# Value projection of four heads at a time, and a new order of the spare PSUM uses, in an attention and expert layer

### What is the reference?

```python
q = (x @ Wq).reshape(B, T, H, D); k = (x @ Wk)...; v = (x @ Wv)...   # B 2, T 1024, H 16, D 64, C 128
q = _rmsnorm(q, q_rms_w); k = _rmsnorm(k, k_rms_w)
gate = softplus(einsum('bthd,hd->bht', k, u_n) / sqrt(D))
bias = -dist * omega_eff[head] * gate[:, :, None, :]                  # causal
attn = softmax(einsum('bihd,bjhd->bhij', q, k) / sqrt(D) + bias)
y = einsum('bhij,bjhd->bihd', attn, v) @ Wproj
out = x + y + experts(xn)     # 32 experts, top 8 of each token, capacity 128
```

### What does the change do?

The values of four heads of a batch (two pairs, 256 columns) are computed in one go: per step two calls of six matmuls of 256 columns in place of two calls of twelve of 128, in steps 0 to 13 and four calls before the loop. The bias columns of two token blocks stand side by side in 128 columns, so a step has four transposes into one bank in place of eight into two. The transposed row maxima go into the gate's bank and are no use of their own. The experts' last matmuls (meo) go from chunk 10 to chunk 8, between the scores of the two heads; the first half's row sums (sum0) from chunk 10 to chunk 4, their normalising on VectorE from chunk 11 to 5. The gate's eight matmuls stay in one row at the end of chunk 8; the gate's bias arithmetic goes from chunk 9 to 10. The values' second buffer lies in what was the bias columns' part of `attn_out_T`, and loads and splits of value weights come every second step.

```diff
...
-PREP = ["k0", "k1", "q0", "q1", "nk0", "nk1", "nq0", "nq1", "gate"]
-PERIOD = [("aug0", 1), ("aug1", 1), ("q0", 2), ("q1", 2), ("sum1", -1), ("mx", 0), ("v0", 1), ("pr0", -1), ("pr1", -1),
-          ("nk0", 2), ("nk1", 2), ("mgu", 0), ("nq0", 2), ("nq1", 2), ("gate", 2), ("v1", 1), ("mrow", 1), ("meo", 0),
-          ("sum0", 0), ("k0", 3), ("k1", 3)]
-ORDER = [(_n, 0) for _n in PREP + ["aug0", "aug1"]] + [(_n, 1) for _n in PREP[:-1]]
-ORDER += [("mrow", 0), ("v0", 0), ("v1", 0), ("gate", 1), ("k0", 2), ("k1", 2)]
+
+PREP = ["k0", "k1", "q0", "q1", "nk0", "nk1", "nq0", "nq1"]
+PERIOD = [("aug", 1), ("q0", 2), ("q1", 2), ("sum1", -1), ("mx", 0), ("va", 0), ("pr0", -1), ("pr1", -1), ("sum0", 0),
+          ("nk0", 2), ("nk1", 2), ("mgu", 0), ("nq0", 2), ("nq1", 2), ("meo", 0), ("gate", 2), ("vb", 0), ("k0", 3),
+          ("k1", 3)]
+USES = {"gate": NPAIR + 1, "va": NPAIR - 2, "vb": NPAIR - 2}
+ORDER = [(_n, 0) for _n in PREP + ["gate", "aug"]] + [(_n, 1) for _n in PREP + ["gate"]]
+ORDER += [("va", -2), ("vb", -2), ("va", -1), ("vb", -1), ("k0", 2), ("k1", 2)]
 for _s in range(NPAIR):
-    ORDER += [(_n, _s + _d) for _n, _d in PERIOD if 0 <= _s + _d < NPAIR]
+    ORDER += [(_n, _s + _d) for _n, _d in PERIOD if 0 <= _s + _d < USES.get(_n, NPAIR)]
 ORDER += [("sum1", NPAIR - 1), ("pr0", NPAIR - 1), ("pr1", NPAIR - 1)] + [("ft", _g) for _g in range(4)]
...
-            def values(p, c):
-
-                if c == 0:
-                    pe.wait_ge(S["wv_hi_ready"], p + 1)
-                    pe.wait_ge(S["wv_lo_ready"], p + 1)
-                o = spare(f"v{c}", p)
-                for j in range(4):
-                    at = batch(p) * T + c * CH + j * P
-                    last = mm3(o[:, j * P:(j + 1) * P], xh[:, at:at + P], xl[:, at:at + P], vh[:, :], vl[:, :])
+            def values(s, h):
+
+                m = s // 2 + 1
+                if s % 2 == 0 and h == 0:
+                    pe.wait_ge(S["wv_hi_ready"], m + 1)
+                    pe.wait_ge(S["wv_lo_ready"], m + 1)
+                o = spare(("va", "vb")[h], s)
+                for j in range(2):
+                    at = batch(2 * m) * T + (4 * (s % 2) + 2 * h + j) * P
+                    last = mm3(o[:, 2 * j * P:2 * (j + 1) * P], xh[:, at:at + P], xl[:, at:at + P], vh[:, :], vl[:, :])
                 last.then_inc(S["spare_ready"], 1)
 
...
-            def gate(p):
-
-                pe.wait_ge(S["qk_ready"], 4 * p + 2)
-                pe.wait_ge(S["u2_ready"], p + 1)
-                o = spare("gate", p)
-                for j in range(TB):
+            def gate(p, blocks):
+
+                if blocks[0] == 0:
+                    pe.wait_ge(S["qk_ready"], 4 * p + 2)
+                    pe.wait_ge(S["u2_ready"], p + 1)
+                    spare("gate", p)
+                o = XB[:, use("gate", p)[0], :]
+                for j in blocks:
                     last = mm(o[:, 2 * j:2 * j + 2], RAW[:, 1, j * P:(j + 1) * P], U2[:, :], start=True, stop=True)
+                if blocks[-1] == TB - 1:
+                    last.then_inc(S["spare_ready"], 1)
+
+            def bias_rows(p):
+
+                pe.wait_ge(S["bias_ready"], p + 1)
+                o = spare("aug", p)
+                for j in range(TB // 2):
+                    last = nc.tensor.transpose(o[:, j * P:(j + 1) * P], R[:, j, :], ident)
                 last.then_inc(S["spare_ready"], 1)
-
-            def bias_rows(p):
-
-                pe.wait_ge(S["bias_ready"], p + 1)
-                for c in range(2):
-                    o = spare(f"aug{c}", p)
-                    for j in range(4):
-                        last = nc.tensor.transpose(o[:, j * P:(j + 1) * P], R[:, 4 * c + j, :], ident)
-                    last.then_inc(S["spare_ready"], 1)
 
...
             def max_row(p):
 
-                o = spare("mrow", p)
                 pe.wait_ge(S["max_ready"], 2 * (p + 1))
-                nc.tensor.transpose(o[0:2 * TB, 0:P], mcol[:, :], ident).then_inc(S["spare_ready"], 1)
+                if p + 1 == NPAIR:
+                    spare("gate", p + 1)
+                o = XB[:, use("gate", p + 1)[0], :]
+                last = nc.tensor.transpose(o[0:2 * TB, P:2 * P], mcol[:, :], ident)
+                last.then_inc(S["spare_ready" if p + 1 == NPAIR else "mrow_psum"], 1)
 
...
-                elif step == 10:
+                elif step == 8:
                     pe.wait_ge(S["h_ready"], s + 1)
...
-            gate(0)
+            gate(0, range(TB))
...
                 max_chunk(0, g)
+            gate(1, range(TB))
             max_row(0)
-            values(0, 0)
-            values(0, 1)
-            gate(1)
+            for k in (-2, -1):
+                values(k, 0)
+                values(k, 1)
             project(2, 1)
...
                     score_chunk(s, 0, i)
                     if len(maxima) == 4:
                         max_chunk(s + 1, maxima[0])
+                    if i == 8:
+                        moe_step(s, i)
                     score_chunk(s, 1, i)
...
                     if i == 2:
                         moe_step(s, i)
-                    if i == 3 and nxt:
-                        values(s + 1, 0)
+                    if i == 3 and prep:
+                        values(s, 0)
                     if i == 4 and s > 0:
                         project_out(s - 1)
+                    if i == 4:
+                        row_sums(s, 0)
                     if i == 5 and prep:
                         head_norm(s + 2, 1)
                     if i == 6:
@@ -604,16 +622,13 @@
                     if i == 7 and prep:
                         head_norm(s + 2, 0)
                     if i == 8 and prep:
-                        gate(s + 2)
+                        gate(s + 2, range(TB))
                     if len(maxima) == 4:
                         max_chunk(s + 1, maxima[3])
                     if i == 9 and nxt:
-                        values(s + 1, 1)
-                    if i == 10 and nxt:
                         max_row(s + 1)
-                    if i == 10:
-                        moe_step(s, i)
-                        row_sums(s, 0)
+                    if i == 9 and prep:
+                        values(s, 1)
...
             def take_bias(p):
 
                 wait(act, S["scores"], 2 * NC * (p - 1))
-                o, free = taken("aug0", p)
+                o, _ = taken("aug", p)
                 for a in range(2):
-                    fn(KM[p % 2][AUG:AUG + 32, a, 0:CH], o[AUG + 32 * a:AUG + 32 * a + 32, :],
-                       ACT.Copy).then_inc(S["bias_rows_0"], 1)
-                act.wait_ge(S["bias_rows_0"], 2 * p + 2)
-                act.sem_inc(free, 1)
+                    rows_of = KM[p % 2][AUG:AUG + 32, a, :].rearrange("r (j e q) -> r e j q", e=2, q=P)
+                    fn(rows_of[:, 0, :, :], o[32 * a:32 * a + 32, :].rearrange("r (j q) -> r j q", q=P), ACT.Copy
+                       ).then_inc(S["bias_rows_0"], 1)
 
             def max_row(p):
 
-                o, free = taken("mrow", p)
+                if p + 1 == NPAIR:
+                    o, _ = taken("gate", p + 1)
+                else:
+                    o = XB[:, use("gate", p + 1)[0], :]
+                    act.wait_ge(S["mrow_psum"], p + 1)
                 wait(act, S["mrow_in"], 16 * p)
-                fn(mrow[:, :], o[0:2 * TB, 0:P], ACT.Copy, scale=-1.0).then_inc(S["mrow_ready"], 1)
+                fn(mrow[:, :], o[0:2 * TB, P:2 * P], ACT.Copy, scale=-1.0).then_inc(S["mrow_ready"], 1)
                 act.wait_ge(S["mrow_ready"], p + 1)
-                act.sem_inc(free, 1)
+                if p + 1 == NPAIR:
+                    act.sem_inc(spare_free[use("gate", p + 1)[0]], 1)
...
+                    if i == 4:
+                        inverse_sums(s, 0)
                     if i == 5 and prep:
                         inverse_rms(s + 2, 1)
                     if i == 6:
@@ -841,14 +862,13 @@
                         round_off(s + 2, 1)
                         inverse_rms(s + 2, 0)
                     if i == 8 and prep:
+                        round_off(s + 2, 0)
+                    if i == 9 and nxt:
+                        max_row(s + 1)
+                    if i == 9 and prep:
                         softplus(s + 2)
-                        round_off(s + 2, 0)
-                    if i == 10 and nxt:
-                        max_row(s + 1)
-                    if i == 10:
-                        inverse_sums(s, 0)
-                    if i == 10 and prep:
-                        split_values(s + 2)
+                    if i == 10 and s % 2 == 1 and s + 3 < NPAIR:
+                        split_values((s + 3) // 2)
...
+                v.tensor_tensor(R4[:, :, :, 17], j3, R4[:, :, :, 16], ALU.subtract).then_inc(S["bias_ready"], 1)
                 dve.wait_ge(S["bias_ready"], p + 1)
+                wait(dve, S["mrow_ready"], p)
                 dve.sem_inc(spare_free[bank], 1)
...
```

(98 more changed lines are left out.)

### What did one profiled run look like?

The page is one execution under the profiler, slowest core; times in us unless marked ns, Lnnn a source line. Parts: engine busy times, 40 slices in busy tenths (PEclk is TensorE's granted clock), DMA queues, the critical chain, the costliest instruction groups (busy, mean ns, idle before and its releaser), DMA issues.

```text
span 847.9 us, 11770 instructions
## 1 busy us (share of the span) xinstructions
PE 776.9 (92%) x3778; PEld 469.2 (55%) x3778; DVE 458.6 (54%) x1249; ACT 452.2 (53%) x909; POOL 397.4 (47%) x266
## 2 busy tenths in 40 slices
PE   2648899999999999999999999999999999999994
PEld 2434656566555656565565655556565656565541
DVE  6664565554637364553737364564747364656412
ACT  2323366555666555555665555565665556554450
POOL 1020247362645546362645546372646447273651
PEclk9856599989999898989999898999999799999996
DMA  5181531708052350707162350808071352617004
GB/s 147 32 194 20 118 73 20 171 1 178 13 130 60 72 119 12 178 1 159 32 132 59 66 125 7 183 1 179 12 154 38 76 114 48 137 21 161 18 6 106
DMA packets 42041, 71.60 MB, mean 84 GB/s; under 512 B 6747, under 2 KB 27995, under 8 KB 41980
## 3 DMA queue, kind: packets, MB, share of 16 engines
q1 hardware_dynamic: 35324, 66.00, 33.9%
q0 software_dynamic: 6144, 4.72, 3.4%
q10 hardware_dynamic: 512, 0.13, 0.1%
HBM read 14.17 MB, written 5.65 MB: 23 GB/s over the span
## 4 chain that ended last, share of the span: by engine, by line
PE 68%; DMA 9%; DVE 9%; SPq 9%; issue 2%; ACT 2%; POOL 0%; DVEq 0%; ACTq 0%; POOLq 0%
PE AV L464 15%; PE SM L431 10%; PE ST L446 8%; PE XB L401 7%; PE ST L447 6%; DMA w_raw<-in_w 6%; SPq L294 4%; PE XB L409 3%; PE XB L473 3%; PE XB L362 3%; SPq L299 3%; SPq L290 2%; PE XB L363 2%; PE XB L364 2%; PE XB L491 2%
## 5 line engine op out<-in xcount | busy, mean ns | idle before, releaser
L1240 POOL TENSOR_TENSOR prob_sums<-prob_sums,probs 128x1024 f32<-128x1024 f32 (+3 forms) x112 | 212.4, 1897 | 150.2 <-ACT probs L758 132.5
L431 PE MATMUL SM<-KM,QM 96*128 96x512 f32 (+3 forms) x384 | 167.5, 442 | 16.9 <-DVE row_max_halves L947 9.7
L758 ACT ACTIVATE probs<-ST 128x512 f32<-128x512 f32 (+3 forms) x320 | 133.1, 461 | 87.7 <-PE ST L452 56.7
L944 DVE CUSTOM_DVE_ANT_0 causal_scores<-SM,causal_of_max 128x128 bf16<-128x128 f32 (+3 forms) x256 | 123.8, 489 | 103.1 <-PE SM L431 95.1
L446 PE MATMUL ST<-cross 128*128 128x512 f32 (+3 forms) x384 | 143.2, 380 | 6.2 <-ACT prob_sums L758 4.5
L464 PE MATMUL AV<-probs,v 128*64 128x512 f32 (+3 forms) x640 | 143.0, 527 | 0.5 <-ACT probs L758 0.5
L431 PEld LDWEIGHTS SM<-KM,QM 96*128 96x128 f32 x384 | 73.2, 192 | 114.3 <-issue 43.3
L447 PE MATMUL ST<-QM,KM 97*128 97x512 f32 (+3 forms) x384 | 133.7, 355 | 0.0
L947 DVE TENSOR_REDUCE row_max_halves<-SM 128x1 f32<-128x512 f32 x128 | 88.3, 690 | 40.0 <-PE SM L431 39.5
L446 PEld LDWEIGHTS ST<-cross 128*128 128x128 f32 x384 | 75.2, 196 | 51.7 <-issue 23.5
L1226 POOL DMA_INDIRECT residual_and_experts<-expert_rows,slot_token_pair x32 | 51.9, 1622 | 80.7 <-DMA residual_and_experts<-expert_rows,slot_token_pair 78.2
(11 more groups left out here) (137 smaller groups left out, 1218.5 us busy)
## 6 DMA issues: line engine op xcount, KB each, us to landing
cross<-qk_hi SPq DMA_DIRECT2D x64, 256.0 KB
cross<-qk_lo SPq DMA_DIRECT2D x64, 256.0 KB, 6.7
KM<-qk_hi SPq DMA_DIRECT2D x32, 256.0 KB, 3.8
QM<-qk_hi SPq DMA_DIRECT2D x32, 256.0 KB, 4.6
w_gate_up<-in_gup SPq DMA_DIRECT2D x16, 192.0 KB, 6.2
w_raw<-in_w SPq DMA_DIRECT2D x16, 128.0 KB, 7.3
w_down<-in_dwn SPq DMA_DIRECT2D x16, 96.0 KB, 6.7
token_table<-attn_out_T SPq DMA_DIRECT2D x1, 1280.0 KB, 5.7
```

What stands on the lines that cost most here:

```text
L431: mm(SM[:, g % 2, 0:w], QM[b][0:MROW, a, ib * P:(ib + 1) * P], KM[b][0:MROW, a, j0:j0 + w], start=True, stop=True).then_inc(S["max_scores" ...
L758: fn(probs(s, i)[:, a, :], ST[:, a, 0:w], ACT.Exp).then_inc(S["probs_ready"], 1)
L944: v.tensor_tensor_reduce(biased[:, g % 2, 0:w], SM[:, g % 2, 0:w], causal[:, CH - w:CH], 1.0, NEG, ALU.add, ALU.max, o).then_inc(S["max_ta ...
L1240: g_.tensor_tensor(sums, sums, probs(s, i), ALU.add).then_inc(S["sums_added"], 1)
```

### What were the times without the change?

| | before |
|---|---|
| median of 3 runs | 847.35 us (844.93 to 850.13) |
| profiled execution: its own time, span | 849.96 us, 847.9 us |
| TensorE busy, matmuls | 776.9 us (92%), 3778 |
| VectorE, ScalarE, GpSimd busy | 458.6, 452.2, 397.4 us |
| mean granted TensorE clock | 0.923 of full speed |
| chain that ended last, TensorE's share | 68% |
| 285 to 330 us, one step: TensorE busy of 45 us, granted clock | 44.36 us, 0.96 |
| 375 to 420 us, one step: the same | 44.54 us, 0.89 |
| 420 to 465 us, one step: the same | 43.72 us, 1.00 |
| VectorE's first add of a projection out (L965), step at 404 us | 404.69 to 405.38 us |
| last row of the two projections out on TensorE (L508), next matmul | 403.63 to 405.51 us, 404.95 us |

### What was predicted before the run?

The prediction took TensorE to bound the loop through its work, waits and clock. It summed 27 us off (values, transposes) and 29 us on (bank wait, row sums, value calls), plus 2 us, and forecast 850 us, range 830 to 872.

### Faster or slower?

The edit cost 1.7% of the run time.

The changed kernel takes 860.62 us, the median of 4 runs (857.36 to 863.55); the kernel before took 846.14 us in its runs up to then. The ratio is 1.0167, with a 95% interval of 1.0101 to 1.0232: slower by about 1.7%. The profiled executions stand closer together than the medians, 855.6 us of span after and 847.9 us before.

The account below looks back on a forecast made before the run.

Parts of the forecast that it names:

- the likeliest case: Whole kernel: a time within 1% of the kernel before, chance 0.38, against 0.28 for faster and 0.34 for slower.
- The wait itself: Chunk 8, early meo: TensorE idles 1.6 us for the queries' first-half bank in each of 14 steps, 22 us.
- the clock as a doubt of either sign: Behind the gate: the new wait may make clock falls more frequent, fuller value matmuls work the other way; no size summed.
- the strongest way to slower: Every step: the clock falls for some 10 us, another 1.5 us per step, and the time ends at 872 us.
- The saving on the values: Value calls: twelve matmuls of 0.12 us replace twenty-four of 0.11 us, 1.2 us per step, about 19 us off.
- The saving on the transposes: Bias columns: four transposes of 0.14 us less per step, 8 us off in all.
- forecast's 27 us: Loop: the sum taken away, 19 us from the value matmuls and 8 us from the transposes.
- the sentence that the loop follows TensorE's work: Whole loop: TensorE is busy nearly all of every step, so time follows its work, its waits and its clock.
- The row sums' wait: Early row sums: they wait for the first projection out's bank, free 0.4 us after TensorE is through, 6 us in all.
- two more value calls ahead of the loop: Before the loop: two more value calls cost about 1 us.
- the fuller value matmuls behind the gate: Behind the gate: fuller value matmuls work against the clock's fall to 0.50; no size given.

### Why was the prediction right, and where its sum was not?

The forecast was 850 us, in a range of 830 to 872 us; 860.6 us was measured, slower by 1.7%. The range held; the likeliest case, a change within 1%, did not come.

**The main cause.** The change puts the experts' last matmuls behind the queries' first norm half in the same PSUM bank, and in TensorE's program ahead of the point where VectorE has read that half. TensorE stands idle there for 1.59 us in each of 14 steps, and in most of them its clock falls behind the idle time. With those matmuls moved a few places later, to the end of the same chunk, where the bank is already free, and nothing else altered, the kernel took 815.6 us: 45 us less than the changed kernel and 3.5% less than the one before. The early place alone, put into the kernel before (with VectorE's reading of the result moved along), raised it from 844.6 to 900.4 us. This one wait turns a gain of 3.5% into a loss of 1.7%.

**The wait itself: right.** The forecast read it from two rows of the trace before, the place where TensorE would come to the bank (419.68 us) and the end of the first half's scaling (421.3 us): 1.6 us, 22 us in all. The trace after has 1.58 or 1.59 us in all 14 steps.

**Its price through the clock: the term that was mis-sized.** The forecast put 22 us of idle time into the sum and left the clock as a doubt of either sign, with 1.5 us per step as the strongest way to slower. Taking the wait away raised the mean granted clock from 150 to 750 us from 0.96 to 0.99 (of 2.4 GHz), which is 18 us of TensorE's time; putting it into the kernel before lowered it from 0.95 to 0.92, again 18 us (the clock is given to 0.01, so either is good to a few us). The length of a step bears it out: from the second to the thirteenth, a step takes 47.5 us with the wait and 44.3 us without it in the changed kernel, 50.7 us and 47.5 us in the kernel before. So the wait cost 3.1 to 3.2 us per step, about twice its length: the idle time, and matmuls at 1.2 GHz behind it. By the Trainium skill's page "TensorE: Matmul & The Clock Gate", section "A second HAM failure mode: psum-queue depth-cycling", another kernel, in bf16 with matmuls of 512 columns, which cycles through PSUM banks, leaves TensorE idle for moments between groups of matmuls, often enough that its clock swings between the two levels. The trace here agrees in most steps: an idle 1.59 us for a bank, and products with the values of 1.51 us in place of 1.08 us some 6 us later. In three of the 13 steps behind the first the same wait was followed by no fall, and in the kernel before the clock falls in most steps with no such wait (0.50 from 376 to 380 us): the wait makes it fall more, and isn't its only cause.

**The saving on the values: half right.** That 256 columns cost 0.12 us where 128 cost 0.11 us was right. But the forecast took all 1.2 us per step as gained, and only the second call of each step gained its part, about 0.6 us. In the first, in chunk 3, TensorE now waits 1.05 us for a row maximum of VectorE in place of 0.43 us, and the distance from the gathered rows to the projection out stays at 5.90 us (5.89 before).

**The saving on the transposes: wrong.** Four transposes fewer were to give 8 us. The chunk behind them starts no earlier, since ScalarE's exponentials of the chunk before aren't through: 0.44 us of waiting that was not there, and 7.70 us between the marks as before (7.71). With those transposes and the first value call issued twice, 1.17 us more work per step, the kernel took 863.4 us, 2.8 us more than without, and the waits shrank instead; a step at full clock grew by 0.1 us. So about 16 of the forecast's 27 us were never on the path. The step that failed is the sentence that the loop follows TensorE's work because TensorE is busy nearly all the time: in these two places another engine set the pace as soon as TensorE had less to do.

**The row sums' wait: there, but made up behind it.** The early row sums were to wait 0.4 us per step for VectorE to give free the bank of the first projection out. They do: they start 1.87 us behind the projections (408.57 to 410.44 us), where the next matmul of the kernel before came 1.32 us behind them, and VectorE's add that frees the bank runs up to 410.32 us:

```profile
409.63 0.69 DVE L988 TENSOR_TENSOR attn_out_T<-XB,attn_out_T 128x512 f32<-128x512 f32 x1 [0.17 <-PE XB L521]
```

But the whole stretch that gained them is only 0.88 us longer, and four such matmuls take 1.0 us wherever they stand, so the 6 us of the forecast's sum did not show. Its 1 us for two more value calls ahead of the loop was too much as well: they are 24 matmuls 0.12 us apart in place of 24 matmuls 0.11 us apart.

**The clock against the kernel before.** In the profiled pair the loop's clock did not get worse, 0.95 before and 0.96 after. Something in the change lifts it, and the wait takes most of that away: without the wait it is 0.99. The forecast named the fuller value matmuls behind the gate, but put no number on them; whether it is they, is open. The other candidate, which no run separates, is the experts' last matmuls, which stand right ahead of the gate in the kernel without the wait. With late matmuls of the experts and the second value call in halves of 128 columns again the kernel took 829.1 us (820.0 to 833.4), and its profiled execution (832.9 us) had 0.97, which does not settle it.

**The first step, not in the forecast.** It took 43.0 us before and 55.6 us after, and TensorE comes to it 4.7 us earlier: 8 us lost, which is the whole difference between the two profiled spans. TensorE waits 5.17 us there for the first gathered rows, which land at 113.9 us, no earlier than before (113.3 us). The DMA engines are full until 112 us in both traces (busy share 0.97 and 1.08 from 108 to 112 us, 0.13 and 0.17 in the four us behind). The clock is at 0.5 to 0.6 for some 8 us behind that wait and for about as long again behind the one for the bank, where it stayed at 1.00 in the first step before. At the granted clocks of these stretches (0.59, 0.55, 0.51, 0.50 and 0.71, each over 4 us) TensorE loses 8.6 us, an estimate, so the slower clock behind the two waits is about what the step lost. That the DMA traffic holds the rows back is argued from the traces, not tested. The kernel with the late matmuls has this slow first step as well (51.2 us) and is 29 us faster than the one before, so it isn't what decided the sign.

**The sum with the sizes that were measured.** The forecast had 847 us, 27 off and 29 on. With the terms above it is 847 us, 11 off for what was saved, 22 on for the wait, 18 on for the clock behind it, 8 on for the first step, and 24 off for the clock that the rest of the change lifts (0.95 to 0.99 over 600 us): 860 us, an estimate. So that the range held was in part luck. Savings put 16 us too high, the clock behind the wait and the first step went towards slower, and the lift of the clock, which had no number in the forecast, made up for more than half of it; without it the same sum is 884 us, outside the range.

**What stays open.** The medians lie 14.5 us apart and the profiled spans 7.7 us. In the profiled pair the steps from the second on take 47.5 us in both kernels: at full clock the changed one is 0.97 us longer, and it lost less to the clock. In the runs without a trace this may have been otherwise. The change also has VectorE write its masked maxima to PSUM in fp32 in place of SBUF in bf16; the reading of the accumulator behind each takes 0.14 us in place of 0.08 us, and VectorE is busy for 468.9 us in place of 458.6 us. No run undid that part alone.

### What carries over to other kernels?

When pieces share two PSUM banks in a fixed order, moving a piece changes whose release it waits for: take the place in the program and the end of the reader two uses earlier from the trace, and leave a distance between them. A short wait at TensorE is to be priced with the slower matmuls behind it, which here doubled it. Work taken off the busiest engine counts only where the next wait on that engine does not end later than the work did: read, place by place, which other engine is nearly as late, and count the rest as zero.

### What was unexpected in the hardware?

A wait of 1.59 us per step, 3.3% of a step of 47.5 us, moved the mean granted clock by 0.03 in both pairs of kernels (0.99 to 0.96 and 0.95 to 0.92), though not in every step: from 442 to 488 us of the changed kernel it stayed at 1.00 with the same wait. In the kernel before with the wait put in alone, the products behind the wait took 1.98 us in place of 1.08 us in the step looked at, and the gate's sixteen matmuls of two columns 3.41 us in place of 1.84 us. With the experts' last matmuls right ahead of the gate and no idle time, the granted clock of a step looked at (440 to 466 us) stayed at 1.00, with the gate's matmuls just as they were.
